# Layer 0's attention inputs: feature-major projection of both batches through device memory, and one attention of eight head groups

### Which function is being tuned?

```python
h = _layernorm(x, axis=-1) * (1 + ca) + sa
# _L0_attn_ref(h, ...): B, S, H = 2, 1024, 256; nh = 16; d = 16
Q, K, V = proj(Wq, bq), proj(Wk, bk), proj(Wv, bv)      # each (B, 16, 1024, 16)
Q = Q * cos + _rotate_half(Q) * sin
K = K * cos + _rotate_half(K) * sin
scores = jnp.einsum('bhqd,bhkd->bhqk', Q, K) / scale
scores = jnp.where(causal, scores, -jnp.inf)
attn = softmax(scores, axis=-1)
out = jnp.einsum('bhqk,bhkd->bhqd', attn, V)
x = x + ga * (out @ Wo.T + bo)
# then: routed FFN of layer 0; attention of layer 1 (squared scores, no maximum); 4 expert blocks
```

### What was edited?

In layer 0 both batches are now projected before any attention, feature by feature: 128 features of queries or keys of 512 tokens are one unit, with bias added by ScalarE. The rotation is a product with a matrix that swaps neighbouring features (TensorE), a multiplication by the cosine (GpSimd), one by the sine and an addition (VectorE). High and low parts go to device memory and come back stacked; the rows of the second batch come back during the attention, issued by GpSimd, in layer 1 as well. The maxima of the first group run beside the projection of the second batch. One attention of eight groups follows, with the first batch's output projection between later groups. Cosine and sine tables are built at the start by copies and transposes, `Q` and both key tiles are filled by five memsets on GpSimd, and the zeroing of the slots is spread over the eight groups. The core of the diff:

```diff
+        no_slots = MR[:, :, :].rearrange("p a b -> p (a b)")
+        TABLE = ON[:, :, :].rearrange("p (a t) d -> p a (t d)", a=2)
+        VALL = V[:, :, :, :].rearrange("p t h c -> p (t h c)")
+        ANGLES = [VALL[:, n * S:n * S + S] for n in range(2)]
+        TURN = MOD[:, 0, 0:P]
+        BQ = BLK[:, 0:4]
...
-        ATTENTIONS = [(0, 0), (0, 1), (1, 0)]
-        GROUPS = (NQ, B * NQ)
-        LAST_ST = (1, 0, "st", B * NQ - 1, TB - 1, 3)
-        LAST_PV = (1, 0, "pv", B * NQ - 1, TB - 1, 1)
+        GROUPS = B * NQ
+        LAST_ST = ("st", GROUPS - 1, TB - 1, 3)
+        LAST_PV = ("pv", GROUPS - 1, TB - 1, 1)
...
-        TAIL_AT = {"move": (-6, 1), "ont": (0, 2), "low": (0, 3), "prj": (1, 1), "gate": (1, 3), "add": (2, 1)}
+        TAIL_AT = ({"move": (-6, 1), "ont": (1, 2), "low": (1, 3), "prj": (2, 1), "gate": (2, 3), "add": (3, 1)},
+                   {"move": (-6, 1), "ont": (0, 2), "low": (0, 3), "prj": (1, 1), "gate": (1, 3), "add": (2, 1)})
...
+        FIRST_MAXES = [("max", 0, i, j) for i in range(TB) for j in range(4)]
+
+        def maxes_beside_unit(n):
+            return FIRST_MAXES[4 * n - 8:4 * n - 4] if n >= 2 else []
+
+        def maxes_beside_v(t):
+            return FIRST_MAXES[24 + t:25 + t]
...
+        def stacked_rows(L, b, c):
+
+            order = [(what, h, n) for what in "qk" for h in range(2) for n in range(3)]
+            if (L, b) == (0, 1):
+                order = [("none", h, 0) for h in range(2)] + order
+
+            def load(eng, part):
+                what, h, r = part
+                if what == "none":
+                    row = STK * h + MH
+                    return eng.dma_start(Q[row:row + 2, 4 * c:4 * c + 4, :].bitcast(F32), slot_mem[0:8 * S // D, :].rearrange(
+                        "(p n a) d -> p n (a d)", p=2, n=4)).then_inc(qk_rows[b][c].sem, 16)
+                stg_out[what].wait(eng, (L, b, c))
+                src = qk_mem[b, c, "qk".index(what)].rearrange("(p h d) n s -> h n d p s", p=4, h=2)
+                dst = (Q if what == "q" else K[h])[STK * h + HD * r:STK * h + HD * r + HD, 4 * c:4 * c + 4, :].bitcast(F32)
+                n = r // 2 if what == "q" else r % 2
+                return eng.dma_start(dst, src[h, n]).then_inc(qk_rows[b][c].sem, 16)
...
+            def staged_batches(L):
+                for b in range(B):
+                    for c in range(2):
+                        staged_out(L, b, c, "q")
+                        staged_out(L, b, c, "k")
+                    for load in stacked_rows(L, 0, b):
+                        load(sp)
...
             zrows = slot_mem.rearrange("(c p r) d -> c p (r d)", p=P, r=2)
-            for c in range(ZEROINGS):
-                sp.dma_start(zrows[c], zero_rows).then_inc(zeroed, 16)
-
-            for b in range(B):
-                for st in STEPS[0]:
-                    if st[0] != "ms":
-                        continue
-                    g, key = st[1], (0, b) + st
-                    scratch = max_rows[b * NQ + g, :, :]
-                    mt_ready.wait(sp, key)
-                    sp.dma_start(scratch, MT[:, :]).then_inc(m_out.sem, 16)
-                    m_out.wait(sp, key)
-                    for j in range(4):
-                        row = STK * (j % 2) + MH
-                        sp.dma_start(Q[row:row + 2, 2 * g + j // 2, :].bitcast(F32),
-                                     scratch[16 * j:16 * j + 16, :].rearrange("(h i) q -> h (i q)", h=2)
-                                     ).then_inc(m_rows.sem, 16)
-
-
-            st_done.wait(sp, (0, 1, "st", NQ - 1, TB - 1, 3))
+            sp.dma_start(zrows[0], no_slots).then_inc(zero_first, 16)
+            sp.wait_ge(rows_init, 5)
+            staged_batches(0)
+            for st in STEPS[0]:
+                if st[0] != "ms":
+                    continue
+                g, key = st[1], (0, 0) + st
+                scratch = max_rows[g, :, :]
+                mt_ready.wait(sp, key)
+                sp.dma_start(scratch, MT[:, :]).then_inc(m_out.sem, 16)
+                m_out.wait(sp, key)
+                for j in range(4):
+                    row = STK * (j % 2) + MH
+                    sp.dma_start(Q[row:row + 2, 2 * (g % NQ) + j // 2, :].bitcast(F32),
+                                 scratch[16 * j:16 * j + 16, :].rearrange("(h i) q -> h (i q)", h=2)
+                                 ).then_inc(m_rows.sem, 16)
+                for c in range(max(1, ZEROINGS * g // GROUPS), ZEROINGS * (g + 1) // GROUPS):
+                    sp.dma_start(zrows[c], no_slots).then_inc(zeroed, 16)
+
...
-            def stage(L, b):
-
-                if b == 0:
-                    pool.memset(V[:, :, :, HD:HD + 1], 1.0).then_inc(stage_init.sem, 1)
-                    if L == 0:
-
-                        stage_init.wait(pool, (L, "ones"))
-                        pool.memset(K[0][STK:P, :, :].bitcast(F32), 0.0).then_inc(stage_init.sem, 1)
-                        stage_init.wait(pool, (L, "KA"))
-                        pool.memset(K[1][0:STK, :, :].bitcast(F32), 0.0).then_inc(stage_init.sem, 1)
-                        stage_init.wait(pool, (L, "KB"))
-                else:
-
-                    pv_done.wait(pool, (L, 0, "pv", NQ - 1, TB - 1, 1))
-                stats_ready.wait(pool, ("A", L))
...
+            def rotate_columns(b):
+
+                def low(n):
+                    c, what, h = UNIT_PARTS[n]
+                    cols = slice(512 * h, 512 * h + 512)
+                    stg_hi.wait(pool, (0, b, c, what, h))
+                    raw = STG[what][1][:, cols]
+                    pool.tensor_tensor(raw, raw.bitcast(F32), STG[what][0][:, cols].bitcast(F32),
+                                       ALU.subtract).then_inc(stg_lo.sem, 1)
+
+                for n, (c, what, h) in enumerate(UNIT_PARTS):
+                    cols = slice(512 * h, 512 * h + 512)
+                    raw = STG[what][1][:, cols].bitcast(F32)
+                    rot_mm.wait(pool, (0, b, c, what, h))
+                    pool.tensor_tensor(raw, raw, TABLE[:, 0, cols], ALU.mult).then_inc(turned.sem, 1)
+                    if n:
+                        low(n - 1)
+                low(len(UNIT_PARTS) - 1)
 
...
+                loads = {2: stacked_rows(L, 1, 0), 4: stacked_rows(L, 1, 1)}
...
+                    if loads.get(g):
+                        if (k, j) == (0, 0):
+                            st_done.wait(pool, (L, b, "st", g - 1, TB - 1, 3))
+                            if L == 0:
+                                pool.wait_ge(zero_first, 16)
+                        loads[g].pop(0)(pool)
...
+            for n, (rows, value) in enumerate(((K[0][0:STK], 1.0), (K[0][STK:P], 0.0), (Q, 0.0), (K[1][0:STK], 0.0), (K[1][STK:P], 1.0))):
+                pool.memset(rows[:, :, :].bitcast(F32), value).then_inc(rows_init, 1)
+                pool.wait_ge(rows_init, n + 1)
+            pool.wait_ge(angle_tr, 2)
+            pool.memset(V[:, :, :, HD:HD + 1], 1.0).then_inc(ones_init, 1)
+            pool.wait_ge(table, 2)
             for b in range(B):
-                project(0, b)
...
+            def rotate_columns(b):
+                normalised_columns(0, b)
+
+                def high(n):
+                    c, what, h = UNIT_PARTS[n]
+                    cols = slice(512 * h, 512 * h + 512)
+                    y_ready.wait(act, (0, b, c, what, h))
+                    act.activation(STG[what][0][:, cols], STG[what][1][:, cols].bitcast(F32), ACT.Copy).then_inc(stg_hi.sem, 1)
+
+                for n, (c, what, h) in enumerate(UNIT_PARTS):
+                    u = (0, b, c, what, h)
+                    qk_mm.wait(act, u)
+                    if c or b:
+
+                        stg_out[what].wait(act, (0, b, 0) if c else (0, b - 1, 1))
+                    kind = 2 * "qk".index(what) + c
+                    act.activation(STG[what][1][:, 512 * h:512 * h + 512].bitcast(F32), PS[:, n % 2, :], ACT.Identity,
+                                   bias=BQ[:, kind:kind + 1]).then_inc(raw_ready.sem, 1)
+                    if n >= 2:
+                        high(n - 2)
+                high(6)
+                high(7)
+                if b == 0:
+                    act.wait_ge(ones_init, 1)
+                for t in range(TB):
+                    v_mm.wait(act, (0, b, t))
+                    act.activation(v_kept(t) if b else V[:, t, :, 0:HD], tile_v(t).rearrange("p (h c) -> p h c", h=HN),
+                                   ACT.Copy).then_inc(v_ready.sem, 1)
+
+            def project_columns(L, b):
+                normalised_columns(L, b)
...
+            act.wait_ge(angle_tr, 2)
+            for n in range(2):
+                act.activation(TABLE[:, n, :], PS[:, (0, 6)[n]:(2, 8)[n], :].rearrange("p a c -> p (a c)"), ACT.Copy).then_inc(table, 1)
+            for b in range(B):
+                rotate_columns(b)
...
+            def rotate_columns(b):
+                normalised_columns(0, b)
+
+                def rotate(n):
```

(159 more changed lines are left out.)

288 lines of the change are left out of this document (62 added, 226 removed).

### Where does the old version spend its time?

The page is one execution under the profiler, slowest core; times in us unless marked ns, Lnnn a source line. Parts: engine busy times, 40 slices in busy tenths (PEclk is TensorE's granted clock), DMA queues, the critical chain, the costliest instruction groups (busy, mean ns, idle before and its releaser), DMA issues.

```text
span 2111.6 us, 30518 instructions
## 1 busy us (share of the span) xinstructions
PE 1838.7 (87%) x9786; PEld 1355.5 (64%) x9786; DVE 1279.0 (61%) x3055; ACT 633.0 (30%) x1126; POOL 558.5 (26%) x847
## 2 busy tenths in 40 slices
PE   4799877997279999981889996899999999999998
PEld 2555465545268898970444544688778878887886
DVE  7777357754623333338445566866676676767668
ACT  2446643564322222225446563300100020001000
POOL 5212351224636445015013433201010000100000
PEclk8889997998589999995999998999999999999999
DMA  9100000001323322122765501000000001000001
GB/s 356 67 3 2 2 1 2 2 4 68 117 90 101 118 84 83 31 79 60 147 132 61 61 1 45 31 20 20 21 20 30 20 11 31 26 24 19 22 10 40
DMA packets 62357, 108.85 MB, mean 52 GB/s; under 512 B 7444, under 2 KB 41750, under 8 KB 61208
## 3 DMA queue, kind: packets, MB, share of 16 engines
q1 hardware_dynamic: 55992, 82.32, 14.8%
q0 software_dynamic: 6240, 24.91, 3.7%
HBM read 69.33 MB, written 37.88 MB: 51 GB/s over the span
## 4 chain that ended last, share of the span: by engine, by line
PE 76%; DVE 14%; issue 3%; ACT 3%; POOL 2%; DMA 2%; SPq 0%; POOLq 0%; DVEq 0%; ACTq 0%
PE PS L1933 50%; PE PS L2129 7%; PE PS L2141 6%; PE PS L1975 4%; POOL slot_mem L1034 2%; DVE MP L1520 2%; PE PS L2232 1%; DVE AC L1866 1%; ACT PR L1225 1%; PE PS L2026 1%; PE PS L1944 1%; PE PS L1979 1%; ACT KA L1156 1%; PE PS L2151 1%; PE PS L1959 1%
## 5 line engine op out<-in xcount | busy, mean ns | idle before, releaser
L1866 DVE SCALAR_TENSOR_TENSOR AC<-PS,WP,AC 128x256 f32<-128x256 f32 x896 | 392.8, 479 | 205.2 <-PE PS L1933 199.9
L1933 PE MATMUL PS<-EH,XH 128*128 128x512 f32 x1024 | 410.2, 401 | 0.2
L1933 PE MATMUL PS<-EH,XL 128*128 128x512 f32 x1024 | 404.8, 395 | 0.0
L1933 PE MATMUL PS<-EL,XH 128*128 128x512 f32 x1024 | 404.5, 395 | 0.0
L1225 ACT ACTIVATE PR<-PS 128x1024 f32<-128x1024 f32 (+4 forms) x448 | 271.8, 653 | 208.1 <-PE PS L2129 206.7
L997 POOL TENSOR_SCALAR_AFFINE_SELECT PR<-PR 128x128 f32<-128x128 f32 x512 | 147.9, 294 | 431.0 <-ACT PR L1225 372.5
L1082 POOL TENSOR_TENSOR EL<-ER,EH 128x1024 fp32r<-128x1024 f32 x32 | 77.4, 2419 | 639.6 <-ACT EH L1316 639.6
L1520 DVE TENSOR_REDUCE MP<-PS 128x1 f32<-128x512 f32 (+3 forms) x384 | 196.4, 553 | 64.9 <-PE PS L1975 46.0
L1933 PEld LDWEIGHTS PS<-EH,XL 128*128 128x128 f32 x1024 | 192.8, 188 | 45.8
L1933 PEld LDWEIGHTS PS<-EH,XH 128*128 128x128 f32 x1024 | 192.9, 188 | 45.6 <-DVE AC L1866 2.0
L1933 PEld LDWEIGHTS PS<-EL,XH 128*128 128x128 f32 x1024 | 193.1, 189 | 42.6
(11 more groups left out here) (317 smaller groups left out, 2828.5 us busy)
## 6 DMA issues: line engine op xcount, KB each, us to landing
slot_mem<-OT SPq DMA_DIRECT2D x68, 256.0 KB, 3.1
ER<-in_ew SPq DMA_DIRECT2D x64, 256.0 KB, 2.8
R<-in_w POOLq DMA_DIRECT2D x12, 896.0 KB, 5.1
qk_mem<-STGR SPq DMA_DIRECT2D x8, 1024.0 KB, 4.6
Q<-qk_mem SPq DMA_DIRECT2D x24, 256.0 KB, 10.1
RW<-in_w POOLq DMA_DIRECT2D x6, 896.0 KB, 5.7
XT<-slot_mem SPq DMA_DIRECT2D x39, 128.0 KB, 2.0
slot_mem<-YO SPq DMA_DIRECT2D x39, 128.0 KB, 1.7
```

Of the source, the lines that this page charges most:

```text
L1866: dve.scalar_tensor_tensor(out=acc, in0=PS[:, 2 + t % 4, e * D:(e + 1) * D], scalar=weights[:, t, e:e + 1], in1=acc, op0=ALU.mult, op1=ALU ...
L1933: ins = pe.matmul(out_, a, w, start=first and n == 0, stop=last and n == len(pairs) - 1, skip_group_check=True)
```

### How long did it take before?

| what | value |
|---|---|
| median of 3 runs | 2107.3 us (2107.11 to 2108.25) |
| the profiled execution | 2113.4 us, span in the trace 2111.6 us |
| busy share of the span | PE 87%, PEld 64%, DVE 61%, ACT 30%, POOL 26% |
| chain that ended last, by engine | PE 76%, DVE 14%, issue 3%, ACT 3%, POOL 2%, DMA 2% |
| TensorE's granted clock, mean of the span | 0.933 |
| maxima of layer 0 (DVE, line 1520), all eight groups | 384 reductions, 196.4 us busy |
| zeroing of the slots | 68 transfers of 256 KB from the SP queue |
| reload of stacked rows in layer 1 (`Q<-qk_mem`) | 24 issues of 256 KB, 10.1 us median to landing |

### What did the forecast say?

Bound by TensorE in the attentions and by chains of small engine-to-engine steps in the projections between them; -188 + 117 + 9 + 12 + 12 = -38 us gave 2069 us, range 2044 to 2096.

### What happened to the run time?

Slower: a run takes 1.3% more time than it did.

The kernel got slower: 2133.6 us (median of 4 runs, 2132.05 to 2138.77) against 2107.2 us, a ratio of 1.0127 with a 95% interval of 1.0109 to 1.0145. The forecast was 2069 us, faster. The profiled execution took 2138.8 us.

A forecast was written before the change was run, and what follows sets the result against it.

The forecast's parts named there:

- The gain from the structure: Layer 0: removes two projections (169 us) and 18.8 us of output projection; adds 117 us for projection, 9 and 12 in attention.
- the joint projection of both batches: Layer 0, first product to first scores: 72.4 us as in layer 1, plus 24.5, 15 and 5 us, 117 us.
- the joint attention: Layer 0: one set of maxima moves in, 9 us more; first batch's output projection between groups adds some 12 us.
- 5 us for rows not yet back from memory: Layer 0, projection of both batches: rows still coming from memory when the maxima want them, 5 us of the 117.
- "12 us" for the start: Kernel start: five memsets of about 7 us on GpSimd instead of two, with table building behind them, 12 us worse.
- The way to be slower that was named: Start memsets hold VectorE, rotation runs unit by unit, GpSimd's loads hold up masks in both layers: about 2125 us; slower 0.06.

### Why was the prediction wrong?

**The main cause.** The change sends layer 0's queries and keys through device memory, and the reload writes only 16 partitions per transfer. Such a reload moves about 125 GB/s with all transfer engines taken, so twelve transfers of 256 KB take some 24 us. Layer 0 has four such sets. TensorE stood idle for 14.5, 6.0 and 3.2 us until rows of three of them were there, and for 21.0 us until the first row maxima had been to memory and back, because their 32 KB went out behind the other set: 44.7 us in all. With the first set written to 128 partitions its rate was about 400 GB/s and the idle time of 14.5 us was gone; with a contiguous source and 16 partitions it stayed (14.1 us). The second cause is the start: five fills of about 7 us on GpSimd instead of two, beside which VectorE's copies do not run. With three fills put later, reloads cut in halves, and the second half's reloads behind the first row maxima, the kernel took 2074.1 us, 1.7% less than the one before, and 5 us above the forecast of 2069. These waits, and the slower products that came with them, are thus what stood between forecast and result.

**The gain from the structure was forecast rightly as a sum.** The forecast gave the joint projection of both batches 117 us from first product to first scores, and the joint attention 21 us more than the two of before (132.9 + 134.1 us), 288 us. In the run with the three edits they took 169.26 - 53.32 = 115.9 and 454.50 - 169.26 = 285.2 us. The terms inside these two sums were not measured one by one, so that each of them was right is not shown.

**"5 us for rows not yet back from memory" was the term that failed.** In the changed kernel TensorE stood idle for 14.5 us before the first maxima, and for 21.0 us until the first row maxima were back, a way for which the forecast had no term: first product to first scores took 218.70 - 65.75 = 153 us, 36 more than forecast. In the attention, where the forecast had put no wait for rows, it stood idle for 9.2 us before rows of the second batch; that attention took 299.4 us, 11 more than forecast. The forecast names no row for its 5 us. The one landing time on its page, 10.1 us, is the median of the transfers into `Q`, the first six in a queue of twelve. The last ones were in the old trace too, in the projection of layer 1 (transfer view of the kernel before, 1015 to 1080 us):

```profile
GB/s 318 328 0 242 403 0 161 348 272 119 124 121 121 116 126 121 121 108 126 126 116 113 124 126 219 413 429 237 10 81 403 161 212 333 234 121 121 124 118 108
...
Q<-qk_mem SPq DMA_DIRECT2D x12, 256.0 KB, 10.5
KA<-qk_mem SPq DMA_DIRECT2D x6, 256.0 KB, 17.9
KB<-qk_mem SPq DMA_DIRECT2D x6, 256.0 KB, 23.1
```

There 23 us to landing hide under the second batch's projection, since layer 1 has no maxima and asks for the rows only at its first scores. Layer 0 asks for them with the third unit of that projection. A stage that is copied brings its transfer along, but not the time in which it was hidden.

Why is it slow? The Trainium skill, page "SBUF — State Buffer", section "Door 1: The DMA port swizzle", says that transfer bandwidth depends on how many of 16 ports the partitions reach, and its table gives partitions 0 to 15 four ports, 104 GB/s measured for 1 MiB and about 109 GB/s at most. The traces show 117 to 126 GB/s for the narrow reloads of the changed kernel (means of 110 to 131, 190 to 213, 295 to 318 and 380 to 400 us), a little above that figure, and about 400 at full width: the page's reason fits, and for the figure the measurement decides. But two narrow reloads to different partitions, issued from two queues at once, moved 139 GB/s (mean of 106 to 126 us) and left the kernel at 2133.8 us, so the ports alone do not explain it all. The Trainium skill, page "DMA: Bandwidth & Descriptors", section "Rules for kernel authors", says of two transfers to disjoint halves of the partitions that they serialize on the same 16 engines; that is closer to what this run showed.

**"12 us" for the start was 27.7 us.** The first product moved from 38.08 to 65.75 us. The forecast put 12 us on three more fills and the tables, without a working; three more fills of about 7 us are 21 us by themselves. That VectorE's copies stand still beside a fill was not in its sum, only in its sentence on how the kernel could end slower. Two copies that take 1.3 us alone took 14.8, and so the statistics behind them began 15 us late. With three fills moved back the first product came at 53.93 us and the kernel at 2122.1, 11.5 us sooner. The old trace had it: an early cast of VectorE, into `BE`, took 6.94 us from 8.39 to 15.33, and GpSimd's second fill ended at 15.25. The Trainium skill, "SBUF — State Buffer", section "SBUF: two separate sides", calls the port pair of VectorE and GpSimd an exclusive lock for a whole instruction, and not a bandwidth split; the copies that ended with the fills agree.

**The sum.** Against the forecast: 36 us to the first scores, 11 in the attention, 16 at the start, 63 in all; the median missed the forecast by 64.6. Behind the attention the span grew by another 1.4 us, which no run explains.

**The way to be slower that was named.** The forecast's one sentence put 2125 us on fills that hold VectorE, a rotation unit by unit, and GpSimd's issuing of loads holding up masks. The first part happened. The others did not decide: in the attention TensorE stood idle 9.2 us for rows and 0.3 us for masks, and first product to first scores fitted the forecast once the waits were gone.

**What a wait costs.** The length of a transfer in the chain is not what TensorE waits, and what it waits is not all that it loses. The two transfers of the attention are 27.0 us long in the chain, TensorE stood idle for 9.2 us of them, and with reloads in halves, where both are gone, the attention was 12.4 us shorter. The products also slowed down. From first product to first scores 363 of them in the trace kept TensorE busy for 91.7 us in the changed kernel, at a mean granted clock of 0.78, and for 84.8 us in the run with the three edits, at 0.90. In the two long waits, from 125 to 135 and from 205 to 215 us, TensorE did nothing and the granted clock was 0.50, the lower of its two levels (1.2 GHz). The zeroing of the slots shows no wait of its own in the chain; it stood among the groups in the run of 2074.1 us as well.

### What carries over to other kernels?

Price a reload by what the whole queue moves until the last byte that the next step needs, from the GB/s of the stretch, and not by the median of one transfer; a rate at a third of that of other transfers, with all engines taken, says look at how many partitions it writes. Read what such a reload costs from the engine's idle time, not from the transfer's length in the chain. When a stage is copied to a place where its result is wanted earlier, take its transfers as exposed until the trace shows what hides them; order them by who needs which part first, and keep small urgent transfers ahead of large ones. A long fill on GpSimd can cost VectorE its whole length where copies of VectorE are on the path (14.8 us for copies of 1.3 us here), so put it where VectorE only waits.

### What was not expected of the hardware?

A transfer of 32 KB took 15.2 us through another queue while narrow reloads ran in theirs, and with its way back 22.0 us, no better than the 22.6 us behind them in the same queue; after they were moved it took 1.8 us. And the shape of what is written, 128 partitions by 2 KB instead of 16 by 16 KB, took a reload from about 125 to about 400 GB/s with the same bytes, number and source.
